# Latent attention: the mixes of two pairs issued together, with a third buffer of turned halves and two mix banks

**Profile.** One profiled execution on the slowest core, in us unless ns is written; L12 is line 12 of the kernel. 1 busy time (PEld: TensorE's weight loads), 2 busy tenths in 40 slices (PEclk: granted clock), 3 DMA queues, 4 the chain that ended last, 5 costly groups with the idle time before them and its releaser, 6 DMA issues. The chain is left out here.

```text
span 4216.5 us, 65326 instructions
## 1 busy us (share of the span) xinstructions
PE 3539.0 (84%) x22227; PEld 2811.2 (67%) x22240; DVE 3003.9 (71%) x6083; ACT 2682.7 (64%) x3506; POOL 1868.9 (44%) x1151
## 2 busy tenths in 40 slices
PE   6867624246999999999999999996788898789999
PEld 4645411124777777787777778785566676689999
DVE  4568677876887888788887888884666666554347
ACT  2334446765887888788777888883566566443443
POOL 0035310002665556555565556661666666463005
PEclk9989856578999999999999999997899999789999
DMA  1057600004887888778877888884367485833224
GB/s 47 0 104 132 121 1 0 0 1 122 150 144 139 149 139 149 138 141 150 139 145 137 148 141 154 155 155 89 60 121 125 81 155 96 220 103 111 75 76 147
DMA packets 1571358, 470.18 MB, mean 112 GB/s; under 512 B 1507174, under 2 KB 1565159, under 8 KB 1569767
## 3 DMA queue, kind: packets, MB, share of 16 engines
q1 hardware_dynamic: 1564903, 449.40, 56.0%
q0 software_dynamic: 6144, 16.79, 1.2%
HBM read 49.00 MB, written 39.58 MB: 21 GB/s over the span
## 5 line engine op out<-in xcount | busy, mean ns | idle before, releaser
L2118 DVE TENSOR_REDUCE d_neg_max<-psum 128x1 f32<-128x1024 f32 x512 | 624.9, 1220 | 249.7 <-PE psum L1859 244.1
L2008 ACT ACTIVATE psum<-psum,d_bias 128x1024 f32<-128x1024 f32 x512 | 557.6, 1089 | 333.9 <-DVE d_bias L2122 330.3
L1859 PE MATMUL psum<-d_KH,d_QH 128*128 128x512 f32 x2048 | 682.7, 415 | 17.7 <-DVE d_halves L2127 10.2
L2127 DVE SCALAR_TENSOR_TENSOR d_halves<-psum,d_halves 128x1024 f16<-128x1024 f32 x512 | 622.9, 1217 | 24.6 <-ACT d_halves L2015 22.1
L1859 PE MATMUL psum<-d_KL,d_QH 128*128 128x512 f32 x2048 | 638.1, 393 | 0.0
L1859 PE MATMUL psum<-d_KH,d_QL 128*128 128x512 f32 x2048 | 637.2, 392 | 0.0
L1818 POOL TENSOR_TENSOR d_KC<-d_KC,d_tap_of 128x1024 f32<-128x1024 f32 x126 | 301.9, 2396 | 563.7 <-ACT d_tap_of L1998 563.7
L2015 ACT ACTIVATE d_halves<-psum 128x1024 f16<-128x1024 f32 x512 | 521.7, 1019 | 3.5
L1859 PEld LDWEIGHTS psum<-d_KH,d_QH 128*128 128x128 f32 x2048 | 360.9, 189 | 129.2 <-issue 40.3
L1859 PEld LDWEIGHTS psum<-d_KL,d_QH 128*128 128x128 f32 x2048 | 385.3, 188 | 86.8
L1859 PEld LDWEIGHTS psum<-d_KH,d_QL 128*128 128x128 f32 x2048 | 385.2, 188 | 86.7
(11 more groups left out here) (477 smaller groups left out, 7842.6 us busy)
## 6 DMA issues: line engine op xcount, KB each, us to landing
f_weights_raw<-in_L_ffn_packed_dram SPq DMA_DIRECT2D x10, 1088.0 KB, 15.7
f_tile<-expert_rows SPq DMA_DIRECT2D x71, 128.0 KB, 2.1
f_expert_out<-f_tile SPq DMA_DIRECT2D x71, 128.0 KB, 1.7
d_probsT<-d_halves SPq DMA_TRANSPOSE x512, 4.3
f_tile<-f_kept_rows SPq DMA_DIRECT2D x64, 128.0 KB, 2.1
expert_rows<-d_group_mixT SPq DMA_DIRECT2D x7, 1024.0 KB, 11.4
residual_stream<-in_x_dram SPq DMA_DIRECT2D x4, 1024.0 KB, 9.4
f_kept_rows<-residual_stream SPq DMA_DIRECT2D x4, 1024.0 KB, 8.6
```

The source lines that it names most:

```text
L1859: last = t.matmul(scores_at(u)[:, cols], q_part[:, ch, j * P:(j + 1) * P], k_part[hh % 2][:, ch, cols], start=k == 0, stop=k == 5)
L2008: a.activation(scores_at(u), scores_at(u), ACT.Exp, bias=bias[u % 2][:, 0:1])\
L2118: v.tensor_reduce(neg_max[u % 2][:], scores_at(u), AXIS.X, ALU.max, negate=True)\
L2127: v.scalar_tensor_tensor(halves[u % 4][:, 1, :], scores_at(u), LIFT, halves[u % 4][:, 0, :], ALU.mult, ALU.subtract).then_inc(probs_low.se ...
```

**Old kernel.**

| what | value |
|---|---|
| time, median of 3 runs | 4217.58 us (4216.5 to 4219.51) |
| profiled execution: time, span | 4218.73 us, 4216.5 us |
| PE, PEld busy in the span | 84%, 67% |
| DVE, ACT, POOL busy in the span | 71%, 64%, 44% |
| first to last mix of this stage | 3027.8 to 3638.9 us |
| 3200 to 3300 us: PE, DVE, ACT, POOL busy | 91.5, 67.6, 69.8, 73.0 us |
| 3200 to 3300 us: granted TensorE clock, DMA share | 0.99, 0.96 |
| one DMA transpose of a unit, median; issue to landing | 2.75 us; 4.8 us |

**Task.**

```python
xn = layernorm(ctx, ...); ln = layernorm(latents, ...)
q  = ln @ W_q
kv = concatenate([xn @ W_kv, ln @ W_kv], axis=1)      # 77 + 1024 rows
k, v = kv[..., :256], kv[..., 256:]
q, k, v = to_heads(q), to_heads(k), to_heads(v)       # 4 heads of 64
qn = rmsnorm(q, q_gamma) * 64 ** -0.5
kn = rmsnorm(k, k_gamma)
sim  = where(mask, einsum('bhid,bhjd->bhij', qn, kn), -max)
attn = softmax(sim)
out  = einsum('bhij,bhjd->bhid', attn, v)
x    = x + heads_together(out) @ W_out + b_out
```

**Change tried.** TensorE mixes two pairs, one behind the other, after every fourth unit (u = 7, 11, 15, ...). Each pair of the two has its own half of the bank, and there are three buffers of turned halves. ScalarE copies both mixes behind each other at the next unit, after both are done. Projections stand after the odd units from the ninth on, and sums on the even units from the tenth on, ahead of the reciprocal.

```diff
-        probsT = [sb(f"probsT{i}", [P, 2 * KB, 2, P], F16) for i in range(2)]
+        probsT = [sb(f"probsT{i}", [P, 2 * KB, 2, P], F16) for i in range(3)]
         mixT = [sb(f"mixT{i}", [P, 2, P]) for i in range(2)]
-        mix_bank = PS[:, 6 * BANK:6 * BANK + 2 * P]
+
+        def mix_at(pair):
+            return PS[:, 6 * BANK + pair % 2 * 2 * P:6 * BANK + (pair % 2 + 1) * 2 * P]
...
-                    if i == 0 and p >= 2:
-                        sp.wait_ge(mixed.sem, mixed.at(p - 1))
+                    if i == 0 and p >= 3:
+                        sp.wait_ge(mixed.sem, mixed.at(p - 2))
...
-                    t.wait_ge(mixT_ready.sem, mixT_ready.at(pair))
+                    if p % 2 == 0:
+                        t.wait_ge(mixT_ready.sem, mixT_ready.at(pair))
+                    mix_bank = mix_at(pair)
...
                 def behind(b, u):          # TensorE
-                    if u >= 5 and u % 2 and (u - 5) // 2 < PAIRS:
-                        mix_values(b, (u - 5) // 2)
-                    if u >= 6 and u % 2 == 0 and (u - 6) // 2 < PAIRS:
-                        project(b, (u - 6) // 2)
+                    if u >= 7 and u % 4 == 3 and (u - 7) // 2 < PAIRS:
+                        mix_values(b, (u - 7) // 2)
+                        mix_values(b, (u - 7) // 2 + 1)
+                    if u >= 9 and u % 2 and (u - 9) // 2 < PAIRS:
+                        project(b, (u - 9) // 2)
...
                 def copy_mix(pair):        # ScalarE
-                    a.wait_ge(mixed.sem, mixed.at(pair + 1))
+                    a.wait_ge(mixed.sem, mixed.at(pair + 2 - pair % 2))
                     a.wait_ge(projected.sem, projected.at(pair - 1))
...
                 def behind(b, u):          # ScalarE
-                    if u >= 6 and u % 2 == 0 and (u - 6) // 2 < PAIRS:
-                        copy_mix(PAIRS * b + (u - 6) // 2)
+                    if u >= 8 and u % 4 == 0 and (u - 8) // 2 < PAIRS:
+                        copy_mix(PAIRS * b + (u - 8) // 2)
+                        copy_mix(PAIRS * b + (u - 8) // 2 + 1)
...
                 def behind(b, u):          # VectorE
+                    if u >= 10 and u % 2 == 0 and (u - 10) // 2 < PAIRS:
+                        add(PAIRS * b + (u - 10) // 2)
                     if u >= 2 and u % 2 == 0 and (u - 2) // 2 < PAIRS:
                         invert(PAIRS * b + (u - 2) // 2)
-                    if u >= 7 and u % 2 and (u - 7) // 2 < PAIRS:
-                        add(PAIRS * b + (u - 7) // 2)
```

More of the change, by code:

```diff
@@ L2550, in _ @@
                     p, i = g // 2, g % 2
-                    if i == 0 and p >= 2:
-                        sp.wait_ge(mixed.sem, mixed.at(p - 1))
+                    if i == 0 and p >= 3:
+                        sp.wait_ge(mixed.sem, mixed.at(p - 2))
                     sp.wait_ge(probs_low.sem, probs_low.at(g + 1))
-                    sp.dma_start_transpose(probsT[p % 2][:, :, i, :], halves[g % 3][:].rearrange("p a s -> p (a s)"))\
+                    sp.dma_start_transpose(probsT[p % 3][:, :, i, :], halves[g % 3][:].rearrange("p a s -> p (a s)"))\
                         .then_inc(turned[g % 4].sem, 16)
@@ L2622, in mix_values @@
                     t.wait_ge(turned[(2 * pair + 1) % 4].sem, unit_turned(2 * pair + 1))
-                    t.wait_ge(mixT_ready.sem, mixT_ready.at(pair))
+                    if p % 2 == 0:
+                        t.wait_ge(mixT_ready.sem, mixT_ready.at(pair))
+                    mix_bank = mix_at(pair)
                     def moving(part, k):
-                        return probsT[pair % 2][:, part * KB + k, :, :].rearrange("p i q -> p (i q)")
+                        return probsT[pair % 3][:, part * KB + k, :, :].rearrange("p i q -> p (i q)")
                     for k in range(TB):
@@ L2785, in copy_mix @@
                 def copy_mix(pair):
-                    a.wait_ge(mixed.sem, mixed.at(pair + 1))
+                    a.wait_ge(mixed.sem, mixed.at(pair + 2 - pair % 2))
                     a.wait_ge(projected.sem, projected.at(pair - 1))
-                    a.activation(mixT[pair % 2][:].rearrange("p i q -> p (i q)"), mix_bank, ACT.Copy)\
+                    a.activation(mixT[pair % 2][:].rearrange("p i q -> p (i q)"), mix_at(pair), ACT.Copy)\
                         .then_inc(mixT_ready.sem, 1)
```

**Effect.** Slower: a run takes 0.81% more time than it did.

The changed kernel takes 4250.68 us (median of four runs, 4246.57 to 4260.43) against 4218.23 us (four runs of the kernel before): a ratio of 1.0081, 95% interval 1.0062 to 1.0099, about 32 us slower. The profiled execution has a span of 4250.7 us against 4216.5 us.

A forecast was written before the change was run, and what follows sets the result against it. TensorE was taken to set the pace within a batch's units. Losing 1.8 to 2.7 us in each of 24 to 28 groups (43 to 76 us), plus about 3 us at the stage's end, gave 4278 us, between 4240 and 4305.

The forecast's parts named there:

- what bounds the units before: Within a batch's units: TensorE sets the pace, a pair taking 6.80 us with only a fraction of a microsecond idle.
- the length of a group: Two pairs in four units: about 15.4 us instead of 13.6, up to 16.3 with the 0.88 us sum; 1.8 to 2.7 lost.
- what the units wait for: Four units without a mix between them: third and fourth wait for exponentials of first and second, as at a batch's start.
- The waits that vanish are already in this sum.: Projections' waits for copied mixes, about 30 us over four batches, vanish; the summed group and stage-end losses already include that.
- the end of the stage: At the stage's end, where the last two mixes stand together: about 3 us more lost.
- strongest way to the other side: Through the four units VectorE and ScalarE keep up, TensorE stays full, projections' waits vanish: about 4190 us; chance of faster 0.12.

**Why the prediction was right in direction and too large.**

The prediction was 4278 us, between 4240 and 4305 us; the kernel takes 4250.7 us. It went the forecast way and lies in the range, with 32 us lost where 60 us were forecast.

**The main cause is the pairing of the mixes.** With two mixes in a row TensorE is away from the scores for 6.4 us, while VectorE and ScalarE hold no more than the two units in the two score areas; in the last batch VectorE then has nothing to do for 6.1 to 6.9 us in each group of two pairs (four units). Afterwards four units follow without a mix, and TensorE waits for the exponentials and sums of the units just scored: 29.5 and 32.8 us over the 24 groups, against 21.5 us of waits for copied mixes before. With the mixes taken apart again, and the third buffer, the two bank halves and the later projections and sums left as they are, the kernel takes 4189.5 us: 61 us less than with the mixes together. Of that difference 59 us lie between unit 7 and unit 31 of the four batches, where the groups stand. Taking the mixes apart also takes their copies apart. A kernel that takes the copies one by one too, but has only one unit's scores between the two mixes, still spends 45.5 us more in the groups than the one with the mixes apart; so the copies alone are not the cause.

**Right: what bounds the units before.** TensorE was said to set the pace with little idle time. Between unit 7 and unit 31 it was busy for 316 of 337 us before, so at most 21 us could be won in that stretch by keeping it fed.

**Right on average: the length of a group.** Two pairs were forecast at 15.4 to 16.3 us instead of 13.6 us. Without other work in the loop they take 15.76 us, and over all 24 groups 16.2 us (388.1 / 24) against 14.05 us before (337.2 / 24). The loss of 2.1 us a group lies within the 1.8 to 2.7 us forecast, and 24 groups make 51 us, within the 43 to 76 us. With the sums put one unit earlier, groups at full clock take 15.22 us, close to the 15.4 us forecast for groups that the sum does not delay. Two things in this were luck: the forecast had no term for the other work in the first three batches, where single groups take 13.3 to 20.8 us (13.6 to 15.4 us before), and without the added busy time told below the loss would be 1.7 us a group, just under the range.

**Partly wrong: what the units wait for.** The third and fourth unit of a group were said to wait for exponentials. In the last batch the fourth does, for 0.97 us; ahead of the third it is the projection that waits, for 1.70 us, for the sum of the pair before. The sum was forecast only as a delay of a maximum. With the sums one unit earlier these waits are gone, and waits for exponentials make up all of the idle time (54.7 us), so the limit that the forecast named is there behind them.

**The step that failed: the sum took the groups for the whole.** The forecast added up a loss for each of 24 to 28 groups and 3 us at the stage's end, and said of the projections' waits for copied mixes, which it put at 30 us over four batches: "The waits that vanish are already in this sum." Before, 21.5 us of them stood between unit 7 and unit 31, where the sum has them, but 15.9 us more stood in the three prologues, for which the sum has no term. Outside the groups the change wins 22 us. No mix now stands before unit 7, where there was one, and the first seven units of four batches take 77.1 instead of 91.9 us. This is work moved away and no idle time saved: TensorE is busy there for 55.4 instead of 71.6 us and idle for 21.7 instead of 20.3 us. That mix goes behind unit 31 instead, where the next batch's prologue follows, and the prologues do not become longer for it: the three take 174.5 instead of 181.9 us, with TensorE idle for 28.5 instead of 37.7 us. The second prologue by the busy time by stretch, from unit 31's mask to the next batch's first scores (us, then PE, PEld, DVE, ACT and POOL busy, granted clock, DMA share, GB/s), before and after:

```profile
3291.50:3349.10 57.60, 45.59 (x264) 31.17 (x262) 34.11 (x51) 31.15 (x60) 30.53 (x27) 0.97 0.19 35
...
3306.50:3362.80 56.30, 47.87 (x292) 34.37 (x290) 34.55 (x54) 31.60 (x60) 28.03 (x27) 0.97 0.19 36
```

In the prologue after the first batch TensorE had waited 5.5 us for copied mixes; in that of the changed kernel this wait is gone and 3.1 us of waits for sums stand there. The waits from 3121 to 3182 us before and from 3132 to 3189 us after (engine, tile, releaser, total us, times, longest):

```profile
PE psum L2648 <- ACT e_mixT L2788: 5.5, 3, 2.0
...
PE psum L2653 <- DVE residual_stream L2898: 3.1, 2, 1.6
```

That these waits are the reason for the whole of the shorter prologues is argued, not shown; that the part wins whenever mixes and projections stand later is shown by the kernel with the mixes apart, whose first units and prologues take 76.8 and 175.5 us.

**Mis-sized: the end of the stage.** About 3 us were forecast for the last two mixes together; from unit 31 of the last batch to the last mix it takes 1.2 us more (15.8 instead of 14.6 us).

**Not seen: the clock.** Of the 51 us lost in the groups, 10 us are added busy time of TensorE: 326.0 us instead of 315.7 us. The first and the third batch have 8.7 us of it, at granted clocks of 0.97 and 0.95 where before all four batches had 1.00; there the products take longer. The two others, at 1.00 and 0.99, have 1.6 us. The terms together: the groups lose 51.0 us, the first units and prologues win 14.8 and 7.4 us, the end of the stage loses 1.2 us. That is 30 us of the 34 us by which the two profiled spans differ; 1.5 us more have passed before the first unit, ahead of all that the change touches, and 2.7 us after the last mix.

The forecast's strongest way to the other side was that VectorE and ScalarE keep up, TensorE stays full and the projections' waits vanish, at about 4190 us. With the mixes together it does not happen. With the mixes apart TensorE does stay full (8.5 us idle between unit 7 and unit 31), and the kernel takes 4189.5 us, but that the figures meet is in part luck: only 8.1 us are won between unit 7 and unit 31, and 21.5 us in the first units and the prologues; 2.7 us are lost elsewhere, which leaves the 27 us.

**What to carry to other kernels.**

In this kernel a long job of the busiest engine was also the cover under which the others worked off what that engine last gave them. It pays to keep such pieces no longer than the work that the buffers in between hold; here two score areas cover one mix of 3.2 us and not two of 6.4 us. To let an engine wait less for a copy, try to move the consumer later and leave the long jobs evenly spaced: here mixes, projections and sums that stand later, with the mixes apart, win 27 us, and pairing the mixes costs 61 us.

**What the runs showed of the hardware that was not expected.**

What an earlier sum saved was taken back by TensorE's clock. With the sums one unit earlier than in the changed kernel TensorE's idle time in the groups fell by 7.4 us and its busy time for the same products rose by 14.1 us, at granted clocks of 0.91 to 0.96 in the four stretches: in one group of the last batch a score product that took 0.50 us before took 0.80 us, at a granted clock of 0.53 (close to 1.2 of 2.4 GHz), after TensorE had been busy for only 4.91 of 6.90 us. The group ahead had the same two waits of about 1 us and kept its clock, so what decides is not shown. In the kernels with evenly spaced mixes the clock in these stretches stayed at 0.98 to 1.00.
